# Layer-0 attention with features on partitions, 512 tokens at a time, the rotation shared between VectorE and GpSimd

**Profiler page.** One profiled execution on the slowest core, in us unless ns is written; L12 is line 12 of the kernel. 1 busy time (PEld: TensorE's weight loads), 2 busy tenths in 40 slices (PEclk: granted clock), 3 DMA queues, 4 the chain that ended last, 5 costly groups with the idle time before them and its releaser, 6 DMA issues. The chain is left out here.

```text
span 3656.2 us, 48453 instructions
## 1 busy us (share of the span) xinstructions
PE 3504.5 (96%) x18249; PEld 2940.8 (80%) x18249; DVE 1873.1 (51%) x2838; ACT 865.3 (24%) x1242; POOL 610.2 (17%) x468
## 2 busy tenths in 40 slices
PE   6999999998899979999999999999999968999999
PEld 5777777775788868888888788888888756889999
DVE  5656665663333245555555655555555576342222
ACT  3333333333210031212212332122212222330000
POOL 1111111110240031111111241111111334000000
PEclk9999999998999989999999989999999879999999
DMA  3110010102661152222222442222222232343332
GB/s 133 34 35 30 23 35 29 35 24 99 239 189 67 67 150 74 70 66 75 71 70 65 121 151 65 70 66 72 70 70 76 63 151 88 95 150 99 110 116 70
DMA packets 250529, 309.15 MB, mean 85 GB/s; under 512 B 70212, under 2 KB 186052, under 8 KB 247876
## 3 DMA queue, kind: packets, MB, share of 16 engines
q1 hardware_dynamic: 246308, 284.22, 25.3%
q0 software_dynamic: 4128, 23.60, 2.1%
HBM read 273.91 MB, written 57.44 MB: 91 GB/s over the span
## 5 line engine op out<-in xcount | busy, mean ns | idle before, releaser
L1400 DVE TENSOR_TENSOR swiglu_y_acc<-swiglu_y_acc,swiglu_d_ps 128x512 f32<-128x512 f32 x704 | 478.7, 686 | 570.7 <-PE swiglu_d_ps L1507 547.3
L1505 PE MATMUL swiglu_gu_ps<-swiglu_xh,swiglu_wts 128*128 128x512 f32 (+1 forms) x1504 | 572.7, 383 | 23.9 <-DVE swiglu_xl L1382 23.5
L1507 PE MATMUL swiglu_gu_ps<-swiglu_xh,swiglu_wts 128*128 128x512 f32 (+1 forms) x1504 | 566.6, 379 | 0.0
L1506 PE MATMUL swiglu_gu_ps<-swiglu_xl,swiglu_wts 128*128 128x512 f32 (+1 forms) x1504 | 566.4, 379 | 0.0
L1172 POOL TENSOR_TENSOR swiglu_wts<-swiglu_raws,swiglu_wts 32x1024 fp32r<-32x1024 f32 x88 | 218.0, 2477 | 1079.5 <-ACT swiglu_wts L1246 1079.5
L1505 PEld LDWEIGHTS swiglu_gu_ps<-swiglu_xh,swiglu_wts 128*128 128x128 f32 (+1 forms) x1504 | 279.8, 186 | 76.8 <-POOL swiglu_wts L1178 13.6
L1507 PEld LDWEIGHTS swiglu_gu_ps<-swiglu_xh,swiglu_wts 128*128 128x128 f32 (+1 forms) x1504 | 280.0, 186 | 57.5
L1506 PEld LDWEIGHTS swiglu_gu_ps<-swiglu_xl,swiglu_wts 128*128 128x128 f32 (+1 forms) x1504 | 280.4, 186 | 50.7 <-issue 0.2
L1505 PE MATMUL swiglu_d_ps<-swiglu_ph,swiglu_wts 128*128 128x512 f32 x672 | 270.4, 402 | 7.1 <-DVE swiglu_y_acc L1400 7.1
L1507 PE MATMUL swiglu_d_ps<-swiglu_ph,swiglu_wts 128*128 128x512 f32 x672 | 263.3, 392 | 0.0
L1506 PE MATMUL swiglu_d_ps<-swiglu_pl,swiglu_wts 128*128 128x512 f32 x672 | 262.3, 390 | 0.0
(11 more groups left out here) (374 smaller groups left out, 6735.9 us busy)
## 6 DMA issues: line engine op xcount, KB each, us to landing
swiglu_raws<-in_WguT SPq DMA_DIRECT2D x86, 512.0 KB, 3.6
swiglu_raws<-own_lora_b SPq DMA_DIRECT2D x264, 128.0 KB, 3.6
conv_toep<-krev SPq DMA_DIRECT2D x32, 1024.0 KB, 5.5
swiglu_raws<-in_WdT SPq DMA_DIRECT2D x44, 512.0 KB, 3.6
moe_x<-own_x SPq DMA_DIRECT2D x8, 2048.0 KB, 12.3
own_lora_b<-in_lora POOLq DMA_DIRECT2D x32, 352.0 KB, 3.1
attn_probT<-in_x SPq DMA_DIRECT2D x16, 512.0 KB, 3.2
attn_prob<-in_x SPq DMA_DIRECT2D x16, 512.0 KB, 3.3
```

Of the source, the lines that this page charges most:

```text
L1400: tt(y, y, d_ps[:, bank, :], ALU.add).then_inc(added, 1)
L1505: mm(out, wh, rh, start=start, stop=False)
L1506: mm(out, wh, rl, start=False, stop=False)
L1507: return mm(out, wl, rh, start=False, stop=stop)
```

**Timings so far.**

| | before |
|---|---|
| time, median of 3 runs | 3658.39 us (3656.22 to 3659.99) |
| profiled execution, its own time | 3657.76 us |
| profiled execution, span in the trace | 3656.2 us |
| mean granted TensorE clock, share of full speed | 0.972 |
| TensorE matmul busy | 3504.5 us, 96% of the span |
| VectorE busy | 1873.1 us, 51% |
| ScalarE busy | 865.3 us, 24% |
| GpSimd busy | 610.2 us, 17% |
| read from and written to device memory | 273.91 MB and 57.44 MB |

**Task.**

```python
def _L0_cond_ref(x, subjects, weights):
    return jnp.einsum('bct,bcd->bdt', x, weights[subjects])

def _L0_attn_ref(x, Wq, Wk, Wv, Wo):
    ...
    q = (x @ Wq).reshape(b, t, N_HEADS, HEAD_DIM).transpose(0, 2, 1, 3)
    k = (x @ Wk).reshape(b, t, N_KV, HEAD_DIM).transpose(0, 2, 1, 3)
    v = (x @ Wv).reshape(b, t, N_KV, HEAD_DIM).transpose(0, 2, 1, 3)
    q, k = _apply_rope(q, cos, sin), _apply_rope(k, cos, sin)
    k_h, v_h = jnp.repeat(k, GROUP_SIZE, axis=1), jnp.repeat(v, GROUP_SIZE, axis=1)
    scores = jnp.einsum('bhqd,bhkd->bhqk', q, k_h) / math.sqrt(HEAD_DIM)
    scores = jnp.where(causal, finfo.min, scores)
    ctx = jnp.einsum('bhqk,bhkd->bhqd', softmax(scores), v_h)
    return ctx.transpose(0, 2, 1, 3).reshape(b, t, D_OUT) @ Wo

def _apply_rope(x, cos, sin):
    x1, x2 = jnp.split(x, 2, axis=-1)
    return jnp.concatenate([x1 * cos - x2 * sin, x1 * sin + x2 * cos], axis=-1)

x = x + _L0_attn_ref(_L0_cond_ref(x, itok_B_0_30, L0_cond_weights), Wq, Wk, Wv, Wo)
...
```

**Patch.** The stage is written anew. The work goes in 4 groups of 512 tokens with features on partitions from the mixing on: a weight chunk is the stationary operand and the group's activations (512 columns) the moving one, so that Q, K and V come out with features on partitions and need no turning, and so does x1. Each group streams its 12 chunks of Wq, Wk and Wv and its 8 chunks of Wo (512 KB each) from memory again through three buffers; each is split by a copy on ScalarE and a subtraction on GpSimd. The scores of one sequence are a unit: four products of 256 columns, one softmax over 128 x 1024 elements (row sums and division now on VectorE), eight transposes and four products of 256 columns with values laid out in blocks. The rotation of a chunk is a shuffle and the cosine product on VectorE, the sine product on GpSimd, and a sum on VectorE that is issued just before the next chunk's rotation or the next softmax. A list made ahead fixes the order of chunks and units on every engine, without register loops. The tables of causal mask, cosine and sine are laid out to match, and the host passes the weights as chunks and x also transposed. The first list below is that order; the rest is the core of what the engines do; what it replaces is the whole of the function printed above.

```diff
+def attention_order():
+    start = [("mix", 0, f) for f in range(KC)]
+    for j in range(12):
+        start.append(("qkv", 0, j))
+        if 4 <= j:
+            start.append(("mix", 1, j - 4))
+        if j in (5, 7):
+            start.append(("v", 0, (j - 5) // 2))
+    turns = []
+    for gr in range(NTB):
+        first, second = [[] for _ in range(KC)], [[] for _ in range(KC)]
+        chunks = [("qkv", gr + 1, j) for j in range(12)] if gr + 1 < NTB else []
+        out = [("wo", gr - 1, j) for j in range(KC)] if gr else []
+        if gr == 0:
+            first[0] = chunks[0:2]
+            counts = (2, 2, 2, 1, 1, 1, 1)
+            at = 2
+        elif gr + 1 < NTB:
+            mix = [("mix", gr + 1, f) for f in range(KC)]
+            first[0] = mix[0:1]
+            second[0] = mix[1:2]
+            for j in range(3):
+                second[0] += [out[j], mix[j + 2]]
+            for j in range(3, 6):
+                first[1] += [out[j], mix[j + 2]]
+            first[1] += out[6:]
+            second[1] = chunks[0:1]
+            counts = (0, 2, 2, 2, 2, 2, 1)
+            at = 1
+        else:
+            second[0] = out[0:1]
+            for u in range(1, KC):
+                first[u] = out[u:u + 1]
+            counts, at = (), 0
+        for u, n in enumerate(counts):
+            first[u + 1] += chunks[at:at + min(n, 1)]
+            second[u + 1] += chunks[at + 1:at + n]
+            at += n
+        assert at == len(chunks)
+        for part in first, second:
+            for u in range(KC):
+                for j, half in ((5, 0), (7, 1)):
+                    if ("qkv", gr + 1, j) in part[u]:
+                        part[u].insert(part[u].index(("qkv", gr + 1, j)) + 1, ("v", gr + 1, half))
+        turns += list(zip(first, second))
+    return start, turns, [("wo", NTB - 1, j) for j in range(KC)]
...
+        NW, NR, GU, C = 3, 3, KC, KC
...
+            def load_w(n):
+                kind, gr, j = WEIGHT[n]
+                sp.dma_start(wr[:, n % NW, :, :], g["attn_w"][j + (12 if kind == "wo" else 0)]).then_inc(w_in[n % NW], 16)
...
+            def low_w(n):
+                pool.wait_ge(w_hi, n + 1)
+                nc.gpsimd.tensor_tensor(wl[:, n % NW, :, :], wr[:, n % NW, :, :], wh[:, n % NW, :, :].bitcast(F32), ALU.subtract).then_inc(w_lo, 1)
+            def block_keys(u):
+                gr, b = u // GU, u % GU
+                if u >= 3:
+                    pool.wait_ge(s_full, 2 * (u - 2))
+                for kc in range(2):
+                    pool.wait_ge(rope_done, roped(gr, kc))
+                    nc.gpsimd.tensor_tensor(kblk[:, u % 3, kc, :, :], kT[:, gr % 2, kc, None, b * SEQ:(b + 1) * SEQ].to_broadcast([P, GRP, SEQ]),
+                                            cst(g, "headblk")[:, :, None].to_broadcast([P, GRP, SEQ]), ALU.mult).then_inc(k_blocked, 1)
+            def sine(gr, j):
+                r = rot[:, roped(gr, j) % 2, :].rearrange("p (b t) -> p b t", t=SEQ)
+                pool.wait_ge(turned_half, roped(gr, j))
+                nc.gpsimd.tensor_tensor(r, r, cst(g, "sin")[:, None, :].to_broadcast([P, GU, SEQ]), ALU.mult).then_inc(sin_done, 1)
+            def follow(work):
+                for w in work:
+                    if w[0] in ("qkv", "wo") and WAT[w] + 2 < len(WEIGHT):
+                        low_w(WAT[w] + 2)
+                    if w[0] == "qkv" and not by_scalar(w):
+                        sine(w[1], w[2])
...
+            def high_w(n):
+                act.wait_ge(w_in[n % NW], 16 * (n // NW + 1))
+                if n >= NW:
+                    act.wait_ge(pj_full, BANK[WEIGHT[n - NW]] + 1)
+                nc.scalar.copy(wh[:, n % NW, :, :], wr[:, n % NW, :, :]).then_inc(w_hi, 1)
...
+            def exponent(u):
+                act.wait_ge(sub_done, u + 1)
+                nc.scalar.activation(prob[:, u % 2, :, :], prob[:, u % 2, :, :], ACT.Exp, scale=HD ** -0.5).then_inc(exp_done, 1)
+            def turned(u):
+                act.wait_ge(t_full, TURNED["t", u] + 1)
+                if u >= 2:
+                    act.wait_ge(pv_full, u - 1)
+                nc.scalar.copy(probT[:, u % 2, :, :], t_ps[:, :, :]).then_inc(t_out, 1)
...
+            def rope(w):
+                _, gr, j = w
+                n = BANK[w]
+                dst = cols(kT[:, gr % 2, j, :]) if j < 2 else q[:, gr % 2, (j - 4) // 4, :, (j - 4) % 4, :]
+                finish_rope()
+                r = rot[:, roped(gr, j) % 2, :]
+                dve.wait_ge(pj_full, n + 1)
+                if roped(gr, j) > 2:
+                    dve.wait_ge(rope_done, roped(gr, j) - 2)
+                nc.vector.stream_shuffle(r, pj_ps[:, n % 3, :], [(d + HD // 2) % HD for d in range(HD)]).then_inc(turned_half, 1)
+                tt(dst, cols(pj_ps[:, n % 3, :]), table("cos"), ALU.mult).then_inc(pj_out, 1)
+                halfway.append((dst, cols(r), pj_out, emptied(n)[1]))
+            def finish_rope():
+                if halfway:
+                    dst, r, sem_cos, count = halfway.pop()
+                    dve.wait_ge(sem_cos, count)
+                    done.append(1)
+                    dve.wait_ge(sin_done, len(done))
+                    tt(dst, dst, r, ALU.add).then_inc(rope_done, 1)
...
+            def softmax(u):
+                finish_rope()
+                pr = prob[:, u % 2, :, :]
+                dve.wait_ge(s_full, 2 * u + 2)
+                if u >= 2:
+                    dve.wait_ge(t_full, TURNED["t", u - 2] + 1)
+                tt(pr, s_ps[:, :, :].rearrange("p a (n k) -> p (a n) k", k=SEQ), cst(g, "causal")[:, None, :].to_broadcast([P, 4 * GRP, SEQ]),
+                   ALU.add).then_inc(s_read, 1)
+                dve.wait_ge(s_read, u + 1)
+                link(nc.vector.tensor_reduce(top[:, u % 2, :], pr, AX, ALU.max))
+                tt(pr, pr, top[:, u % 2, :, None].to_broadcast([P, 4 * GRP, SEQ]), ALU.subtract).then_inc(sub_done, 1)
+                dve.wait_ge(exp_done, u + 1)
+                link(nc.vector.tensor_reduce(den[:, u % 2, :], pr, AX, ALU.add))
+                link(nc.vector.reciprocal(den[:, u % 2, :], den[:, u % 2, :]))
+                tt(pr, pr, den[:, u % 2, :, None].to_broadcast([P, 4 * GRP, SEQ]), ALU.mult).then_inc(p_done, 1)
...
+            def bank_free(n):
+                if n >= 3:
+                    pe.wait_ge(*emptied(n - 3))
+            def mixing(w):
+                _, gr, f = w
+                n = BANK[w]
+                bank_free(n)
+                if f in (0, 4):
+                    pe.wait_ge(x_in[f // 4], 16 * (gr + 1))
+                if f == 0:
+                    pe.wait_ge(mix_in, 16 * GU * (gr + 1))
+                for a in range(TT):
+                    m = nc.tensor.matmul(pj_ps[:, n % 3, a * P:(a + 1) * P], x_tok[:, a, f * P:(f + 1) * P], mix[:, a, :], start=True, stop=True)
+                m.then_inc(pj_full, 1)
+            def product(w):
+                kind, gr, j = w
+                n, s = BANK[w], WAT[w] % NW
+                bank_free(n)
+                if kind == "qkv":
+                    high, low = tokens(gr)
+                    pe.wait_ge(*emptied(BANK["mix", gr, C - 1]))
+                else:
+                    high, low = context(gr)
+                    pe.wait_ge(ctx_lo, GU * (gr + 1))
+                pe.wait_ge(w_lo, WAT[w] + 1)
+                for k in range(C):
+                    for i, (a, b) in enumerate(((wh[:, s, k, :], high), (wh[:, s, k, :], low), (wl[:, s, k, :], high))):
+                        m = nc.tensor.matmul(pj_ps[:, n % 3, :], a, b[:, k, :], start=k + i == 0, stop=k == C - 1 and i == 2)
+                m.then_inc(pj_full, 1)
...
+            def scores(u):
+                gr, b = u // GU, u % GU
+                if u:
+                    pe.wait_ge(s_read, u)
+                for kc in range(2):
+                    pe.wait_ge(k_blocked, 2 * u + kc + 1)
+                    pe.wait_ge(rope_done, roped(gr, 7 + 4 * kc))
+                    for c in range(2):
+                        m = nc.tensor.matmul(s_ps[:, kc, 256 * c:256 * c + 256], q[:, gr % 2, kc, b, 2 * c:2 * c + 2, :].rearrange("p m t -> p (m t)"),
+                                             kblk[:, u % 3, kc, :, :].rearrange("p i k -> p (i k)"), start=True, stop=True)
+                    m.then_inc(s_full, 1)
+            def turn(u):
+                pe.wait_ge(p_done, u + 1)
+                pe.wait_ge(t_out, TURNED["t", u])
+                flat = prob[:, u % 2, :, :].rearrange("p n k -> p (n k)")
+                for kc in range(2):
+                    for c in range(2):
+                        for r in range(2):
+                            at = 512 * kc + 256 * c + P * r
+                            m = nc.tensor.transpose(t_ps[:, kc, 256 * r + P * c:256 * r + P * c + P], flat[:, at:at + P], ident)
+                m.then_inc(t_full, 1)
+            def weighted(u):
+                gr, b = u // GU, u % GU
+                pe.wait_ge(t_out, TURNED["t", u] + 1)
```

(271 more changed lines are left out.)

332 lines of the change are left out of this document (49 added, 283 removed), and 2 rows, old and new, of the table NAMES.

**After the run.** The kernel now needs 4.2% less time.

| | before | after |
|---|---|---|
| time, median | 3658.86 us (4 runs) | 3505.36 us (4 runs, 3504.46 to 3508.46) |
| ratio, 95% interval | | 0.9583 (0.9566 to 0.9600) |
| profiled execution, its own time and span | 3657.76 and 3656.2 us | 3504.46 and 3502.9 us |
| mean granted TensorE clock | 0.972 | 0.962 |
| end of attention (last matmul, or x1's turning) | 890.5 us | 736.5 us |

The account below looks back on a forecast made before the run. TensorE was taken to set attention's pace: 234 us of its work removed, some 20 us lost beside single weight chunks and another 25 given back, net about 190, hence 3468 us, 8 times in 10 between 3435 and 3515.

Parts of the forecast that it names:

- work taken from TensorE: In attention, fewer and shorter score products, weighted sums and transposes free 234 us; the dense products and mixing keep about 450 us.
- some 45 would come back as waiting: In attention, units with one weight chunk lose some 20 us; pipeline filling and draining and streamed weights cost another 25.
- a score product: In attention, 128 score products go from 512 columns at 1.02 us to 256 at about 0.51, minus 65 us.
- a product with the values: In attention's weighted sums, 128 groups at 1.08 us become 128 products of 256 columns at about 0.51, minus 73 us.
- The transposes: On TensorE in attention, 1,024 transposes become 320, at 1.09 us for eight, minus 96 us.
- what is given back: Softmax of about 8.5 us costs 14 one-chunk units 1 to 2 us each, some 20; pipeline and streamed weights 25.
- the 190 forecast: Whole kernel: a net gain of about 190 us, giving 3468 us; chance of faster by over 0.2% 0.94.
- The sine on GpSimd: In the rotation, the sine product on GpSimd hides, at worst a microsecond of waiting per rotation.
- The way to a slower kernel: In-order engines' waits put 32 softmaxes of 8.5 us in line with TensorE: attention 944 us, kernel near 3710; slower 0.04.

**Why the prediction was right, and where its sizes were off.**

**What made the kernel faster is work taken from TensorE.** The forecast said that attention goes at TensorE's pace, that fewer and shorter score products, products with the values and transposes would free 234 us there, of which some 45 would come back as waiting. The measured 3505.36 us lies inside the forecast range (3435 to 3515), 37 us above its point of 3468. The time fell by 153 us, all of it inside attention, which ends near 736.5 us and not at 890.5. In the kernel before, with its own tiles and loops, leaving out about 190 us (by its rows) of just these operations and of TensorE's other transposes, and nothing on other engines, took 136 us off. In the changed kernel, repeating 166 us of them brought 97 us back, and 123 us where GpSimd's work had been moved out of the softmax's way and TensorE had less waiting to fill. So neither the features on partitions as such, nor the loops, nor the streamed weights are needed to explain the gain.

**The size of the work.** Subtract the waits from attention's length and TensorE's time is 845 us before and 636 after: 209 less, not 234. With GpSimd's split of the weights cut to 8 columns, the same products took 614 us, at a granted clock in attention of 0.97 and not 0.94. That is 231 less than before, so nearly all that is missing is the lower clock, which the forecast put at nothing. But that its sum of work came out within 3 us is in part luck, as its terms were off in both directions. The forecast took half of the 512-column row for 256 columns, 0.51 us for a score product and for a product with the values. The repeated work shows 0.43 us (1.73 for four) and 0.22 us (1.73 for eight): the latter have 64 stationary columns and write two halves of the partitions, and cost half, so this term was 37 us too small. The transposes were costed by a row's duration, 1.09 us for eight, where eight follow one another in 0.87 us, so that term was 19 us too large. The rest of the differences was not taken apart. The Trainium skill, "TensorE: Matmul & The Clock Gate", Part 3, says that small products placed in different column groups of the array run at the same time; the 0.22 beside 0.43 us agrees.

**The step that was mis-sized is what is given back.** The forecast lost 1 to 2 us in each of 14 units that have one weight chunk beside them, 20 us, for a softmax of about 8.5 us whose passes each take 1.22 us. The division took 2.80 us, the softmax 9.3, and TensorE waited 50 us for it in 16 places and then ran at a lower clock: units of the last group came every 13.68 us, where they came every 10.61 us once the collision was gone. The cause is a neighbour that the forecast costed only by its own time, GpSimd's split of a weight chunk (2.39 us): it starts during the softmax's sum and is in flight when the division starts, in 30 of 32 units. With the split cut to 8 columns the division fell to 1.24 us, the wait to 17 us and the kernel to 3447.49 us, 58 us less. With the full split started earlier, by ScalarE's copy put ahead of the exponential, the kernel took 3461.76 us. Against the kernel before that is 197 us gained with the split moved and 211 with it gone, more than the 190 forecast; the collision is the reason why 153 was measured. In the terms of the forecast, 25 of the missing 37 us show as TensorE time (209 and not 234, 22 of them the lower clock by the 614 us above) and 11 as waiting (56 us more than before and not 45). With the split cut to 8 columns the waits grew by only 21 us, so the 45 was too much for a softmax without the collision and too little for one with it.

The Trainium skill, "GPSIMD Engine Reference", section Specifications, says that GpSimd shares its SBUF interfaces with VectorE and contends with instructions that have two SBUF inputs. The trace agrees: the division, with two inputs in SBUF, took 2.86 us when it started beside a split. With the split moved ahead, the reduction for the maximum, with one, ran beside a split from end to end in 16 units and took 1.22 us in each. The trace of the kernel before had the collision too: of two passes of one shape, the subtraction (L394) reads two tiles in SBUF and took 0.69 us, or mostly 1.03 to 1.15 where GpSimd's product for the keys was in flight at its start; the masking (L389) reads PSUM and one tile in SBUF:

```profile
L394 DVE TENSOR_TENSOR attn_prob<-attn_prob,attn_top 128x512 f32<-128x512 f32 x120 | 110.1, 918 | 4.2
L389 DVE TENSOR_TENSOR attn_prob<-attn_s_ps,const 128x512 f32<-128x512 f32 x120 | 82.5, 687 | 15.1 <-PE attn_tr_ps L461 12.6 <-PE attn_s_ps L514 2.1 <-issue 0.3
```

**The sine on GpSimd** was said to hide, at worst with a microsecond of waiting per rotation. VectorE waited some 20 us for it in 40 rotations, and it costs 11 us: with the sine product on VectorE the kernel took 3494.34 us. TensorE's wait for the softmax fell from 50.0 to 44.5 us, and its time without waits from 636 to 630 us for the same products.

**The way to a slower kernel**, every softmax in line with TensorE, did not come about: TensorE waited for the softmax in 16 of 32 units, 3.1 us on average and not 8.5. The forecast's 944 us for that way is not the sum of its own terms either: 650 and 32 times 8.5 are 922.

**What to carry to other kernels.**

When work is taken off the engine that sets the pace, cost the next chain behind it at the durations that it will have beside its new neighbours, not at those of quiet rows: here an operation with two SBUF inputs on VectorE that started while GpSimd's subtraction ran ended only 1.1 us after it. Where the order on a third engine decides when the two meet, moving one copy can be worth more than moving work: 44 us here, and 11 us for the sine. And an engine that waits does not only lose the wait: TensorE came back at a lower clock behind its waits for the softmax (2.86 us each in the last group), and this cost some 22 us here.

**What the runs showed of the hardware that was not expected.**

- VectorE's division of 128 x 1024 in SBUF took 1.23 us alone and 2.86 us when GpSimd's 2.34 us subtraction was in flight at its start; it ended 1.08 us after that subtraction did. Reductions with one SBUF input kept their 1.22 us beside the same subtraction.
- The granted clock was 0.83 of full speed between 650 and 700 us of the changed kernel, where TensorE waited 2.86 us once in each 13.68 us. That is a mean of its two levels (1.2 and 2.4 GHz): transposes right behind such a wait took 1.97 us for eight, in a full stretch 1.04. With waits of 1.29 us, in the kernel without the split, eight transposes right after the wait took 1.09 us, close to the 1.04 of a full stretch.
- Two products with 64 stationary columns to different halves of the partitions took the time of one with 128: 0.22 us each beside 0.43.
